# A fused attention and feed-forward kernel on 8 cores: the opening in another order

## The chip, the cores and the metric

The kernel runs on the 8 cores of one Trainium2 chip, one batch entry of the input on each, with no exchange between them. The metric is the device time of the slowest core in microseconds. Cores 0 to 3 are one die, 4 to 7 the other. An engine's name is short in the rows: PE is TensorE (PEld its weight loads), DVE VectorE, ACT ScalarE, POOL GpSimd and SP SyncE, which only issues transfers; a q behind a name is that engine's queue.

## The reference, cut to what matters

```python
B, S, HIDDEN, HEADS, HEAD_DIM = 8, 512, 256, 32, 8
x = hidden_states                                  # fp32
h = layernorm(x)
q, k, v = h @ wq.T, h @ wk.T, h @ wv.T             # 32 heads of 8
scores = q @ k.T / sqrt(HEAD_DIM) + rel_bias       # [512, 512] per head
x = x + (softmax(scores) @ v) @ wo.T
g = layernorm(x)
gate, up = split(g @ ternary(w_gate_up).T)         # 2 * 1024
x = x + rms_norm(silu(gate) * up) @ ternary(w_proj).T
```

The bias depends only on the distance of two positions, clipped at 63 on either side. ternary() replaces each group of 64 weights by -1, 0 or 1 times the mean of their magnitudes.

## The kernel before, in words

A core holds 512 rows of x. Its 32 heads are worked on in 16 *units* of two heads; two units make a *group* of four heads. A unit has 8 *tiles* of scores (4 blocks of 128 queries by 2 heads), each 128x512 and one bank of PSUM. Three banks (0 to 2) turn in a rotation over the tiles; between tiles the rotation also holds, for some units, the transposed maxima ("max") and the sums of weight groups ("sum"). A turn can start only when the turn three before it has been read.

For precision q and k are written as three bf16 parts each. The projections come out in four *chunks* of 128 rows, each with the q and k of two groups. ScalarE writes the first part (`head`), VectorE the other two (L543 to L547). The parts go to DRAM (`parts_scr`) and from there as operand rows into `q_op` and `k_op`, 9 combinations of parts by 8 elements, 72 rows, by `load_queries` and `load_keys`. The buffers have four slots, one per group. The rows from 64 up of a slot hold in part what is the same for all heads (far and key rows, the "static" rows, L489), which the loads partly overwrite. They serve the far part of the bias.

For each tile VectorE adds the bias and takes the row maxima (L728). POOL splits the maxima of a unit into bf16 parts (L698 to L701), TensorE transposes them (L814), ScalarE copies them out (L753) and SP puts them as rows into `q_op` (L655). Then for each unit and each block of 128 keys comes a *step*: `shifted` (L829) computes the transposed scores less their maxima, `near` (L838) adds the near part of the bias, ScalarE takes the exponential (L769), and `values` (L859) multiplies with v. `tensor_order` writes down the whole sequence of TensorE; the table `AHEAD` says how many tiles are issued before each step. ScalarE runs through the same list, and VectorE through the tiles.

Beside it the weights of the second half are quantised in 12 steps from unit 2 on: POOL loads `w_raw` (L394) after the split of a unit, ScalarE takes magnitudes and signs (L296, L297, at tile 3 of unit 2 + b), TensorE their group sums, VectorE scales and a comparison, POOL the products (L318 to L325). After the last unit the output projection, the second layer norm and the feed-forward part follow.

The opening of before: SP loads x and the weights of q and k, ScalarE's queue the rest; x is normalised and transposed; all four chunks are projected into banks 3 to 6 in one run (L608), and all are split before the first tile; the projections of v (L850) use banks 3 and 4.

## Time and profile before

| | |
|---|---|
| median of 3 runs | 225.5 us (223.56, 225.5, 233.23) |
| the profiled execution | 223.9 us, span 222.0 us |
| spans of the cores | 216.0 to 222.0 us |
| PE busy | 190.0 us, 86% |
| DVE busy | 154.6 us, 70% |
| ACT busy | 108.5 us, 49% |
| POOL busy | 98.3 us, 44% |
| chain that ended last | PE 61%, DVE 20%, ACT 8%, DMA 4%, issue 3% |

The rows are of core 2, the slowest of this execution. "Busy" is a share of the whole span, which has several stages with different limits. The last maximum of a tile ends at 155 us; the exponentials and values run on until 177, and the feed-forward part to the end.

### The profile page before, as it was taken

The numbers are of one execution on the slowest core, as the hardware profiler recorded it, in microseconds if no ns is written. First come the engines' busy times: TensorE is split into PE (matmuls) and PEld (weight loads), VectorE is DVE, ScalarE is ACT, GpSimd is POOL, SyncE is SP. The second block draws the span as 40 slices with busy tenths as digits, with TensorE's granted clock in tenths as the row PEclk, the third lists the DMA queues.
The fourth block names the chain that finished last, engine by engine and source line by source line (L and its number), as shares of the span: only waits on it lengthen the run. The fifth ranks groups of instructions, "written<-read, shape, count | busy, mean of one in ns | idle before, by whom it ended". The sixth has DMA issues, their size and how long they took to land.

```text
span 222.0 us, 3874 instructions; the slowest of 8 cores (216.0 to 222.0 us)
## 1 busy us (share of the span) xinstructions
PE 190.0 (86%) x1356; PEld 78.6 (35%) x1356; DVE 154.6 (70%) x400; ACT 108.5 (49%) x171; POOL 98.3 (44%) x162
## 2 busy tenths in 40 slices
PE   2589568998989869988988988988899887999993
PEld 0454321221222212322222222222122155888882
DVE  0878599885868887989889889887600669721421
ACT  3023310235245745777667767656478633453440
POOL 3316001320376784898669669667100002343341
PEclk9999975555579988999999999999699979999999
DMA  5542430368032350440230220100201000000101
GB/s 113 147 30 63 144 149 0 99 197 248 6 96 87 106 170 18 148 153 21 70 106 8 89 94 1 57 19 0 73 3 54 21 0 0 0 4 0 49 3 47
DMA packets 8209, 14.94 MB, mean 67 GB/s; under 512 B 1428, under 2 KB 4605, under 8 KB 8189
## 3 DMA queue, kind: packets, MB, share of 16 engines
q1 hardware_dynamic: 6445, 10.37, 15.5%
q0 software_dynamic: 944, 3.41, 5.0%
q10 hardware_dynamic: 800, 0.91, 1.7%
q8 instruction: 11, 0.18, 0.3%
...
## 4 chain that ended last, share of the span: by engine, by line
PE 61%; DVE 20%; ACT 8%; DMA 4%; issue 3%; ACTq 1%; POOL 1%; POOLq 0%; DVEq 0%
PE ps L859 12%; PE ps L829 11%; PE ps L809 11%; DVE ps L728 10%; PE ps L1160 6%; PE ps L1173 6%; PE ps L838 5%; DVE w_over L313 4%; ACT probs L769 4%; DMA eyes<-in_eyes 3%; PE ps L1138 2%; PE ps L596 2%; PE ps L814 1%; DMA parts_scr<-split 1%; DVE w_scale L308 1%
## 5 line engine op out<-in xcount | busy, mean ns | idle before, releaser
L728 DVE CUSTOM_DVE_ANT_0 ps<-ps,toep 128x512 f32<-128x512 f32 x128 | 85.6, 712 | 16.7 <-PE ps L809 16.3
L769 ACT ACTIVATE probs<-ps 128x1024 f32<-128x1024 f32 x64 | 65.0, 1023 | 39.3 <-PE ps L838 38.9
L809 PE MATMUL ps<-k_op,q_op 72*128 72x512 bf16 x128 | 54.1, 444 | 2.9 <-DVE row_max L728 2.0
L829 PE MATMUL ps<-q_op,k_op 123*128 123x512 bf16 x128 | 42.8, 419 | 1.3 <-ACT probs L769 1.3
L859 PE MATMUL ps<-probs,v_st 128*16 128x512 f32 x256 | 36.7, 641 | 0.4 <-ACT probs L769 0.4
L809 PEld LDWEIGHTS ps<-k_op,q_op 72*128 72x128 bf16 x128 | 12.6, 102 | 49.6 <-DVE row_max L728 32.7
L698 POOL CAST max_parts<-row_max 128x8 bf16<-128x8 f32 x16 | 3.1, 191 | 52.8 <-DVE row_max L728 52.8
L838 PE MATMUL ps<-near_t,hot 96*32 96x160 bf16 (+2 forms) x512 | 21.9, 245 | 0.0
L728 DVE DVE_READ_ACCUMULATOR2_ANT row_max<- 128x1 f32 x128 | 17.7, 138 | 0.0
L1032 DVE TENSOR_TENSOR probs<-probs,ps 128x256 f32<-128x256 f32 x16 | 6.7, 419 | 15.5 <-PE ps L1160 13.9
L838 PEld LDWEIGHTS ps<-near_t,hot 96*32 96x32 bf16 x512 | 8.0, 96 | 26.4 <-issue 26.4
L990 DVE RECIPROCAL sums_T<-sums_T 96x128 f32<-96x128 f32 (+1 forms) x5 | 7.1, 1424 | 14.5 <-DMA sums_T<-ctx_scr 14.5
L1160 PE MATMUL ps<-xnT,w_guT 128*128 128x256 f16 x128 | 16.4, 273 | 0.7 <-ACT xnT L1083 0.7
L324 POOL TENSOR_TENSOR w_dif<-w_dif,w_over 128x512 bf16<-128x512 bf16 x12 | 16.5, 1374 | 0.9
L1173 PE MATMUL ps<-w_pT,probs 128*128 128x256 f32 x64 | 16.7, 383 | 0.0
L829 PEld LDWEIGHTS ps<-q_op,k_op 123*128 123x128 bf16 x128 | 10.8, 101 | 15.9 <-ACT probs L769 4.7
L959 POOL TENSOR_TENSOR rstd<-var_eps,consts 128x1 f32<-128x1 f32 x4 | 2.4, 588 | 31.0 <-DVE var_eps L1011 31.0
L313 DVE SCALAR_TENSOR_TENSOR w_over<-w_scale,w_abs 128x512 bf16<-128x512 bf16 x12 | 15.5, 1292 | 0.0
L319 POOL TENSOR_TENSOR w_dif<-w_abs,w_dif 128x512 bf16<-128x512 bf16 x12 | 14.5, 1211 | 0.9
L978 POOL TENSOR_TENSOR probs<-probs 128x256 f32<-128x256 f32 x12 | 8.7, 726 | 13.1 <-ACT probs L1101 13.1
L318 POOL TENSOR_TENSOR w_dif<-w_scale,w_abs 128x512 bf16<-128x512 bf16 x12 | 13.9, 1162 | 0.1
L1160 PEld LDWEIGHTS ps<-xnT,w_guT 128*128 128x128 bf16 x128 | 12.4, 98 | 3.8 <-ACT xnT L1083 0.8
...
## 6 DMA issues: line engine op xcount, KB each, us to landing
...
```

Source lines behind the costliest of these rows:

```text
L313: nc.vector.scalar_tensor_tensor(out=w_over[:, b % 2], in0=w_scale[:, b % 2], scalar=0.5 + 2.0 ** -9, in1=w_abs[:, b % MAG_BUFS], op0=ALU. ...
L318: chain.link(nc.gpsimd.tensor_tensor(w_dif[:], w_scale[:, b % 2], w_abs[:, b % MAG_BUFS], ALU.subtract))
L319: chain.link(nc.gpsimd.tensor_tensor(w_dif[:], w_abs[:, b % MAG_BUFS], w_dif[:], ALU.add))
L324: chain.link(nc.gpsimd.tensor_tensor(w_dif[:], w_dif[:], w_over[:, b % 2], ALU.mult))
L728: nc.vector.tensor_tensor_reduce(out=ps[:, bank, :], in0=ps[:, bank, :], in1=toep[:, P * qt:P * qt + S][:, ::-1], scale=1.0, scalar=-3.0e3 ...
L769: nc.scalar.activation(probs[:, kt % 2, 2 * pair:2 * pair + 2, :], ps[:, bank:bank + 2, :], ACT.Exp).then_inc(exp_done, 1)
L809: nc.tensor.matmul(ps[:, bank_of("tile", u, i), :], q_op[0:QK_ROWS, head, P * qt:P * qt + P], k_op[0:QK_ROWS, head, :], start=True, stop=T ...
L829: last = nc.tensor.matmul(ps[:, SHIFT_BANK + 2 * pair + s, :], k_op[0:ALL_ROWS, head, P * kt:P * kt + P], q_op[0:ALL_ROWS, head, :], start ...
L838: last = nc.tensor.matmul(ps[32 * j:32 * j + 32, SHIFT_BANK + 2 * (u % 2) + s, lo:hi], hot[:], near_t[:, off:off + hi - lo], start=False, ...
L859: last = nc.tensor.matmul(ps[32 * h:32 * h + VW, CTX_BANK, :], v_st[:, kt, GH * g + h, :], probs[:, kt % 2, h, :], start=(kt == 0), stop=( ...
L1160: last = nc.tensor.matmul(ps[:, banks[n % 2], 0:HALF_S], w_guT[:, i % C, first:first + P], x_T[:, i, cols], start=(i == 0), stop=(i == 2 * ...
L1173: last = nc.tensor.matmul(ps[:, DOWN[half][v], 0:D], hidden_T[n % 3][:, P * v:P * v + P], w_pT[:, j, :], start=(j == 0), stop=(j == NF - 1 ...
```

## The change

- Units 0 and 1, the first group, no longer take their scores from `q_op` and `k_op`. The host hands over a matrix `w0_t` with the weights of these four heads spread so that each head's 8 columns start at a multiple of 32. TensorE projects q and k of the group with it in fp32 into banks 4 and 5, ScalarE and VectorE copy them to `qk0`, and a tile is one fp32 matmul of 8 rows, at partitions 0, 32, 64 or 96.
- Only chunk 0 is projected and split before the first tile. Chunks 1 to 3 are turns of the score banks, at tiles (2,2), (4,4) and (6,4). ScalarE's `head` and VectorE's `parts_of` are at the same places.
- The static rows of slots 0 and 1 stay with VectorE; those of slots 2 and 3 are copied by POOL (`last_static`) after the split of unit 1 and ahead of the first load of `w_raw`.
- Max 1 moves from tile (2,3) to tile (2,6), max 0 from (1,3) to (1,2).
- Two of the four tiles of v are projected before the first scores, two between the tiles of unit 0 and 1, in banks 6, 4, 5, 6. The memset of the context bank is gone.
- `warm` and `fill` matmuls on a tile of zeros are added: 16 in the opening, 7 between the first tiles, 4 in the first steps. The old warm-up matmuls on x go.
- The transfers are dealt out anew: both halves of x on SP, `wqk` after the first half has landed, then `w0`; the trip of `ext` through DRAM and the load of `wv` on ScalarE's queue; the loads of group 2 and 3 on SP in four parts.

ScalarE, around the magnitudes of the first quantisation step (w_abs, w_sgn), with the copies of the maxima (max_rows). Before:

```order
L769 ACTIVATE probs<-ps 128x1024 [waits st_done]
L753 CAST max_rows<-ps 24x128 [waits maxT_done]
L296 ACTIVATE w_abs<-w_raw 128x512 [waits raw_in0]
L297 ACTIVATE w_sgn<-w_raw 128x512
L769 ACTIVATE probs<-ps 128x1024 [waits st_done] x2
```

And now:

```order
L585 ACTIVATE split<-ps,gains 128x512 [waits qk_done]
L818 ACTIVATE probs<-ps 128x1024 [waits st_done]
L314 ACTIVATE w_abs<-w_raw 128x512 [waits raw_in0]
L315 ACTIVATE w_sgn<-w_raw 128x512
L802 CAST max_rows<-ps 24x128 [waits maxT_done]
L818 ACTIVATE probs<-ps 128x1024 [waits st_done] x2
```

The copy of max 1 stood ahead of the magnitudes and stands behind them; the head of chunk 1 is new there.

POOL, between the split of unit 1's maxima and that of unit 2. Before:

```order
L701 TENSOR_TENSOR max_parts<-max_rest,max_parts 128x8 [waits pool_own]
L394 DMA w_raw<-in_w_gu 128x2x512
L698 CAST max_parts<-row_max 128x8 [waits maxT_done,s_maxed]
L699 TENSOR_TENSOR max_rest<-row_max,max_parts 128x8 [waits pool_own]
L700 CAST max_parts<-max_rest 128x8 [waits pool_own]
```

And now:

```order
L747 TENSOR_TENSOR max_parts<-max_rest,max_parts 128x8 [waits pool_own]
L506 COPY q_op<-far_row 64x2048 [waits far_rows_set,key_row_set,maxp_ready]
L506 COPY k_op<-key_row 64x2048 [waits static_set]
L506 COPY q_op<-far_row 64x2048 [waits static_set]
L506 COPY k_op<-key_row 64x2048 [waits static_set]
L417 DMA w_raw<-in_w_gu 128x2x512 [waits static_set]
L744 CAST max_parts<-row_max 128x8 [waits maxT_done,s_maxed]
```

Four copies have come in ahead of the load.

SP, from the first rows of maxima to the loads of group 3 (L655 and L696 are the rows of maxima, L252 and L270 queries, L263 and L281 keys, L399 and L422 parts to DRAM). Before:

```order
L655 DMA q_op<-max_rows 3x8x128 [waits maxr_ready]
L252 DMA q_op<-parts_scr 24x1x2048 [waits parts_out2,far_rows_set]
L252 DMA q_op<-parts_scr 24x1x2048 x2
L263 DMA k_op<-parts_scr 24x1x2048 x3
L655 DMA q_op<-max_rows 3x8x128 [waits maxr_ready]
L252 DMA q_op<-parts_scr 24x1x2048 x3
L263 DMA k_op<-parts_scr 24x1x2048 x3
```

And now:

```order
L696 DMA q_op<-max_rows 3x8x128 [waits maxr_ready] x2
L422 DMA parts_scr<-split 128x3x512 [waits parts_ready]
L270 DMA q_op<-parts_scr 24x1x2048 [waits parts_out2,static_set]
L270 DMA q_op<-parts_scr 24x1x2048 x2
L696 DMA q_op<-max_rows 3x8x128 [waits maxr_ready]
L281 DMA k_op<-parts_scr 24x1x2048 x3
L696 DMA q_op<-max_rows 3x8x128 [waits maxr_ready]
L270 DMA q_op<-parts_scr 24x1x2048 x3
L281 DMA k_op<-parts_scr 24x1x2048 x3
```

The keys of group 2 (first L281 here) stand behind the rows of max 2, and the queries of group 2 behind those of max 1 and the store of chunk 1.

The diff at its core:

```diff
-MAX_AT = (3, 3) + (6,) * (NP - 2)
+MAX_AT = (2,) + (6,) * (NP - 1)
+CHUNK_AT = {(2, 2): 1, (4, 4): 2, (6, 4): 3}
+FILL_STEPS = 4
...
         order.append(("shifted", u, kt))
+        if step < FILL_STEPS:
+            order.append(("fill", 0, 0))
...
-    for t in range(T):
-        order.append(("project_v", t, 0))
+    order += [("project_v", 0, 0), ("project_v", 1, 0), ("fill", 0, 0)]
+    for n in range(2, 18, 2):
+        tiles(n)
+        order.append({8: ("project_v", 2, 0), 10: ("project_v", 3, 0)}.get(n, ("fill", 0, 0)))
...
+FIRST_BANKS = (4, 5)
+V_BANKS = (6, 4, 5, 6)
...
     def sync(sp):
         load_x(sp, 0)
-        sp.dma_start(fixed_sb[STATIC], fixed).then_inc(fixed_in, 16)
+        load_x(sp, 1)
+        sp.wait_ge(d["x_in"][0], 16)
         sp.dma_start(d["wqk"][:], wqk_t.rearrange("(c p) n -> p c n", p=P)).then_inc(qk_w_in, 16)
+        sp.dma_start(d["w0"][:], w0_t.rearrange("(c p) n -> p c n", p=P)).then_inc(first_w_in, 16)
...
     def sync_later(sp, part):
 
         if part == 0:
-            sp.wait_ge(d["far_rows_set"], 4)
+            sp.wait_ge(d["parts_ready"], 2)
+            parts_to_dram(sp, 2, 2)
+            sp.wait_ge(d["static_set"], 4)
             sp.wait_ge(parts_out[2], 16)
             load_queries(sp, d, 2)
+        elif part == 1:
             load_keys(sp, d, 2)
-        else:
+        elif part == 2:
             load_queries(sp, d, 3)
             load_keys(sp, d, 3)
-            sp.wait_ge(d["parts_ready"], 4)
-            parts_to_dram(sp, 4, 2)
-            parts_to_dram(sp, 6, 2)
+        else:
+            sp.wait_ge(d["parts_ready"], part)
+            parts_to_dram(sp, 2 * part - 2, 2)
...
+    def last_static(pool):
+        pool.wait_ge(d["maxp_ready"], 2)
+        pool.wait_ge(key_row_set, 1)
+        pool.wait_ge(d["far_rows_set"], 1)
+        for n, (op, row, slot) in enumerate(((q_op, far_row, 2), (k_op, key_row, 2), (q_op, far_row, 3),
+                                             (k_op, key_row, 3))):
+            copy_rows(nc.gpsimd, op, row, slot).then_inc(d["static_set"], 1)
+            pool.wait_ge(d["static_set"], n + 1)
...
         act.wait_ge(ext_done, 1)
         nc.scalar.copy(ext[:], ps[0:1, EXT_BANK, 0:EXT]).then_inc(ext_ready, 1)
+        act.wait_ge(ext_ready, 1)
+        act.dma_start(ext_scr, ext[:]).then_inc(ext_out, 16)
+        act.wait_ge(ext_out, 16)
+        act.dma_start(toep[:, SIDE:SIDE + SKEW], bass.AP(ext_scr.tensor, 0, [[1, P], [1, SKEW]])).then_inc(toep_in, 16)
+        act.dma_start(near_f[:], bass.AP(ext_scr.tensor, NEAR0, [[0, PARTS], [1, 32], [1, NEAR]])).then_inc(near_in, 16)
+        act.dma_start(d["wv"][:], wv_t.rearrange("(c p) n -> p c n", p=P)).then_inc(d["v_w_in"], 16)
...
     def tensor(pe):
+        def warm_up(n):
+            for _ in range(WARM_UP[n]):
+                nc.tensor.matmul(ps[:, WARM_BANK, :], warm[:, 0:P], warm[:], start=True, stop=True)
...
+        pe.wait_ge(xT_copied, 2)
         pe.wait_ge(qk_w_in, 16)
-        pe.wait_ge(xT_copied, 2)
-        for a in range(4):
-            for c in range(C):
-                last = nc.tensor.matmul(ps[:, QK_BANK + a, :], d["wqk"][:, c, P * a:P * a + P],
-                                        xnT[:, c, :], start=(c == 0), stop=(c == C - 1))
-            last.then_inc(qk_done, 1)
+        project_chunk(pe, 0)
+        pe.wait_ge(first_w_in, 16)
+        for n in range(2):
+            project(pe, d["w0"][:, :, P * n:P * n + P], FIRST_BANKS[n]).then_inc(first_done, 1)
...
+        max_in_rows(1)
         d["sync_later"](sp, 0)
-        max_in_rows(1)
-        d["sync_later"](sp, 1)
         for g in range(NG):
+            if g in (1, 3):
+                d["sync_later"](sp, 3 + g // 2)
...
             if g + 1 < NG:
                 max_in_rows(2 * g + 2)
+            if g == 0:
+                d["sync_later"](sp, 1)
...
             split_max(u)
+            if u == 1:
+                d["last_static"](pool)
             if u in RAW_AFTER:
                 d["load_raw"](pool, RAW_AFTER[u])
...
+                if (u, i) in CHUNK_AT:
+                    d["parts_of"](dve, chain, CHUNK_AT[u, i])
...
         def scores(u, i):
             qt, head = i // 2, place(u, i % 2)
+            if u < 2:
+                rows = slice(32 * head, 32 * head + HD)
+                nc.tensor.matmul(ps[:, bank_of("tile", u, i), :], d["qk0"][rows, 0, P * qt:P * qt + P],
+                                 d["qk0"][rows, 1, :], start=True, stop=True).then_inc(s_done, 1)
+                return
...
+        def fill():
+
+            nc.tensor.matmul(ps[:, CTX_BANK, :], d["idle"][:, 0:P], d["idle"][:], start=True, stop=True)
```

## Rows read from the trace of the kernel before

**Rows 1.** The page, costliest groups: operation, shapes, count, busy us, mean ns, idle before.

```profile
L728 DVE CUSTOM_DVE_ANT_0 ps<-ps,toep 128x512 f32<-128x512 f32 x128 | 85.6, 712 | 16.7 <-PE ps L809 16.3
```

**Rows 2.** Windows of core 2: stretch, length, busy us (count) by engine, clock, DMA.

```profile
4.00:8.00 4.00, 0.09 (x1) 0.09 (x1) 1.95 (x5) 0.70 (x2) 0.00 (x0) 1.00 0.80 197
36.00:40.00 4.00, 3.29 (x8) 0.64 (x7) 3.81 (x13) 0.26 (x1) 0.79 (x4) 0.50 0.01 2
...
60.00:64.00 4.00, 4.00 (x22) 1.04 (x22) 2.24 (x6) 2.06 (x3) 3.82 (x4) 0.50 0.43 131
...
82.00:90.00 8.00, 7.87 (x57) 1.95 (x49) 5.91 (x15) 5.06 (x6) 4.53 (x8) 0.83 0.22 68
...
114.00:122.00 8.00, 7.26 (x68) 2.22 (x67) 7.38 (x19) 5.39 (x7) 5.73 (x9) 1.00 0.09 29
```

**Rows 3.** Timeline of the opening: start us, length us, engine, line, operation, count.

```profile
2.46 0.46 ACTq L557 DMA_DIRECT2D wv<-in_wv_t  x1
...
8.88 0.36 SPq L415 DMA_DIRECT2D toep<-ext_scr  x1
...
9.28 0.84 SPq L416 DMA_DIRECT2D near_f<-ext_scr  x1
...
13.76 0.59 ACT L564 COPY xnT<-ps 128x512 f32<-128x512 f32 x1 [0.59 <-PE ps L601]
...
14.49 7.11 PE L608 MATMUL ps<-xnT,wqk 128*128 128x512 f32 x16 [0.77 <-ACT xnT L564]
...
16.48 0.69 ACT L570 ACTIVATE split<-ps,gains 128x512 bf16<-128x512 f32 x1 [2.14 <-PE ps L608]
...
17.20 0.75 DVE L543 SCALAR_TENSOR_TENSOR rest<-ps,gains,split 128x512 f32<-128x512 f32 x1 [1.53 <-ACT split L570]
...
18.55 0.85 DVE L547 TENSOR_TENSOR split<-rest,split 128x512 bf16<-128x512 f32 x1
...
21.43 1.94 PE L850 MATMUL ps<-wv,xnT 128*128 128x256 f32 x8
...
30.96 0.63 DVE L728 CUSTOM_DVE_ANT_0 ps<-ps,toep 128x512 f32<-128x512 f32 x1
```

**Rows 4.** Timeline of POOL: first operation of a unit's split (units 1 to 4, 15).

```profile
41.74 0.19 POOL L698 CAST max_parts<-row_max 128x8 bf16<-128x8 f32 x1 [4.40 <-DVE row_max L728]
...
48.53 0.19 POOL L698 CAST max_parts<-row_max 128x8 bf16<-128x8 f32 x1 [4.90 <-DVE row_max L728]
...
58.69 0.18 POOL L698 CAST max_parts<-row_max 128x8 bf16<-128x8 f32 x1 [8.49 <-DVE row_max L728]
...
67.89 0.19 POOL L698 CAST max_parts<-row_max 128x8 bf16<-128x8 f32 x1 [2.31 <-DVE row_max L728]
...
155.36 0.19 POOL L698 CAST max_parts<-row_max 128x8 bf16<-128x8 f32 x1 [1.05 <-DVE row_max L728]
```

**Rows 5.** Timeline of PE: four value matmuls in four column groups.

```profile
71.08 1.09 PE L859 MATMUL ps<-probs,v_st 128*16 128x512 f32 x8
```

**Rows 6.** Timelines of POOL and DVE: what lies nearest to a static copy on POOL.

```profile
0.78 1.80 POOL L447 MEMSET v_st<- 128x2048 f32 x1
...
10.33 0.28 POOL L454 CAST id<-eyes 128x128 f16<-128x128 f32 x1
...
60.38 1.17 POOL L318 TENSOR_TENSOR w_dif<-w_scale,w_abs 128x512 bf16<-128x512 bf16 x1
...
21.29 0.69 DVE L489 COPY k_op<-key_row 64x2048 bf16<-64x2048 bf16 x1
```

**Rows 7.** Timeline of ACT: the first magnitudes, and the copy of max 2.

```profile
47.41 0.63 ACT L296 ACTIVATE w_abs<-w_raw 128x512 bf16<-128x512 f32 x1 [3.72 <-DMA w_raw<-in_w_gu]
...
55.82 0.26 ACT L753 CAST max_rows<-ps 24x128 bf16<-24x128 f32 x1 [1.84 <-PE ps L814]
```

**Rows 8.** Timeline of SP's queue: keys of group 2, rows of max 1.

```profile
41.09 2.04 SPq L263 DMA_DIRECT2D k_op<-parts_scr  x3
...
43.72 0.77 SPq L655 DMA_DIRECT2D q_op<-max_rows  x1
```

More of the change, by code:

```diff
@@ new lines, in vector, with head @@
+        copy_rows(nc.vector, k_op, key_row, 0).then_inc(d["key_rows_set"], 1)
+        copy_rows(nc.vector, q_op, far_row, 0).then_inc(d["far_rows_set"], 1)
+        parts_of(dve, chain, 0)
+        dve.wait_ge(first_done, 2)
+        nc.vector.tensor_copy(d["qk0"][:, 1, :], ps[:, FIRST_BANKS[1], :]).then_inc(d["qk0_ready"], 1)
+        copy_rows(nc.vector, k_op, key_row, 1).then_inc(d["key_rows_set"], 1)
+        copy_rows(nc.vector, q_op, far_row, 1).then_inc(d["far_rows_set"], 1)
+    def head(act, a):
+        act.wait_ge(qk_done, a + 1)
+        if a == 0:
+            act.wait_ge(gains_set, 1)
+        nc.scalar.activation(split[:, a, 0, :], ps[:, chunk_bank(a), :], ACT.Identity, scale=gains[:, 0:1]
+                             ).then_inc(head_part, 1)
@@ L581, in scalar, with project, project_chunk @@
         side(SIDE + SKEW, SIDE + SKEW - 1)
-        act.wait_ge(parts_out[0], 16)
-        load_keys(act, d, 0)
-        head(2)
-        head(3)
-    def tensor(pe):
+    def project(pe, w, bank):
+        for c in range(C):
+            last = nc.tensor.matmul(ps[:, bank, :], w[:, c, :], xnT[:, c, :], start=(c == 0), stop=(c == C - 1))
+        return last
+    def project_chunk(pe, a):
+        project(pe, d["wqk"][:, :, P * a:P * a + P], chunk_bank(a)).then_inc(qk_done, 1)
+    def tensor(pe):
+        def warm_up(n):
+            for _ in range(WARM_UP[n]):
+                nc.tensor.matmul(ps[:, WARM_BANK, :], warm[:, 0:P], warm[:], start=True, stop=True)
+        pe.wait_ge(warm_set, 1)
+        warm_up(0)
         pe.wait_ge(rel_in, 16)
@@ L590, in tensor @@
         nc.tensor.matmul(ps[:, EXT_BANK, 0:EXT], eighths[:], rel_sb[:], start=True, stop=True).then_inc(ext_done, 1)
+        warm_up(1)
         pe.wait_ge(eyes_in, 16)
         for half in range(2):
-            pe.wait_ge(d["x_in"][half], 16)
-            for n in range(WARM_UP[half]):
-                nc.tensor.matmul(ps[:, WARM_BANK, 0:D], d["id32"], x_sb[:, T // 2 * half, :], start=True, stop=True)
             pe.wait_ge(xn_ready, half + 1)
```

150 lines of the change are left out of this document (81 added, 69 removed).

## The prediction

> **What bounds the kernel now.** I read the page first, then the table of windows, then the opening in order of time, then the queues one by one. The group of the page with the row maxima shows 128 of them at 712 ns [rows 1]; they start every 0.65 us when nothing is late, and no tile of scores is free before its maximum is taken. So VectorE paces the middle of the program. The windows show when TensorE can keep up: in a steady stretch the clock is 1.00 and VectorE is busy 7.38 of 8 us, while from 36 to 64 us the clock is 0.50, the lower of its two levels [rows 2]. Before that the first maximum starts only at 30.96 us [rows 3]: the chain there is projections, splitting, a trip through DRAM, loads. POOL's split of the maxima, one per unit of 8 tiles, is a milestone of each unit: 41.74, 48.53, 58.69, 67.89 and at last 155.36 us [rows 4]. Unit 3 takes 10.16 us and unit 4 9.20; the twelve units from 58.69 to 155.36 take 8.06 on the mean. What follows the last one does not change with this edit.
>
> All sums are against this profiled execution, 223.9 us with its span of 222.0. It lies 0.7% under the median shown, 225.5, and near the lowest run, so I forecast on its scale. I call 2%, or 4.5 us, the least difference that counts, which is about what a measurement of this kernel can tell.
>
> **The opening, gain.** The copies of the transposed x ended at 14.35 (second one 13.76 + 0.59) and the projection began at 14.49. Now x loads first and fixed_sb no longer holds VectorE, so the transposes come earlier and another thing is last: ScalarE's queue now waits for the landing of ext_scr and issues three loads before the copies. In the rows that landing freed the queue at 8.88, and the three issues cost 0.36, 0.84 and 0.46 [rows 3]: 10.6. Two copies of 0.59 give 11.8, the projection starts at 11.9, 2.6 us earlier. Then TensorE has chunk 0 and the two fp32 matrices for units 0 and 1, three pairs at 7.11 / 4 = 1.78: 17.2. VectorE's side is in time: head at 16.48 - 14.49 = 1.99 after the start plus 0.69, parts 2.2 (17.20 to 19.40 [rows 3]), so 16.8, then the copy of k and two of 0.61 each at 19.3. Two tiles of V cost 1.94 [rows 3], so 19.2, and a first fp32 score of 0.89 (7.11 / 8) and 0.2 of latency (1.99 - 1.78) starts the maxima at 20.2 instead of 30.96. No store, no load by SP is left in that chain. Gain 10.7 us.
>
> **The first 16 tiles.** They now take fp32 passes of 0.89 rather than one bf16 pass. I let two tiles in different row groups overlap, as the four column groups of the values do (four fp32 matmuls of 512 columns, 8 records, in 1.09 us [rows 5], where one alone has 0.89). With three banks and a fill after each pair this gives about 1.4 us a pair, where VectorE needs 1.3; a tile of V costs 0.97 and leaves 0.9 idle on VectorE; the turn of max 0, followed by the other tile of V and an fp32 score, leaves 1.2. Sum 16 x 0.65 + 0.7 (pairs) + 0.9 + 1.2 = 13.2. Unit 1 ends at 33.4 instead of 41.74. The gain is 8.3 us here. Bounds: 10.4 (nothing shows) and 17 (all tiles in sequence).
>
> **Chunk 1 in the turns.** After two tiles of unit 2 VectorE waits for 1.78 of TensorE and 0.69 of ScalarE less its two tiles, and then works 2.2: unit 2 takes 5.2 + 1.3 + 2.1 = 8.6 where it took 6.8.
>
> **What moved behind it, loss.** Three queues are reordered, and each holds a wait that the rows of before do not have.
> POOL: the four static copies of slots 2 and 3 (64x2048 each) now stand between the split of unit 1 and the first load of w_raw. Their price on POOL is in no row. VectorE does one in 0.61 to 0.69 [rows 6], the low bound. From POOL's rows, a one-input cast takes 0.28 for 128 columns, a memset of 2048 takes 1.80, and a two-input bf16 operation 1.17 for 512 columns [rows 6], which would be 4.5 for 2048, the high bound. I take 1.9, near the memset, which writes as many columns, plus 0.1 for the semaphore between them: 8.0 for four.
> ScalarE: max 1 has moved behind the magnitudes of step 0, which wait for that load. In the rows w_abs started 47.41 - 41.74 = 5.7 after the split began, and the engine had already waited 3.72 for it [rows 7], at no cost to the tiles, because the maxima were copied before. Now the copy of max 1 comes at 5.7 + 8.0 + 1.05 (w_abs and w_sgn) + 0.26 = 15.0 after the end of unit 1. Tile (3,0) uses the bank of max 1. It would be wanted at 8.6; it is ready at 15.4. That is a stall of 6.8 us of VectorE, and it puts the start of unit 3 at 48.8, where it was 48.5. The whole gain is spent there.
> TensorE has nothing to do meanwhile either. I therefore take the low clock for what comes next, as in unit 3 of before: 10.2 us, plus 1.0 because shifted (1,0) needs max 1's rows, which land some 2 us after their issue. Unit 3 ends at 60.0.
> SP: the keys of group 2 are issued behind the rows of max 2, where they used to be issued at 41.09 [rows 8]. Max 2 was copied 7.3 us after the start of unit 3 (55.82 [rows 7]); now at 57.1 with that extra 1.0. Then 0.26, 0.77 for the rows, 2.04 for three key loads [rows 8] and 2 to 3 to land: 62.4, and with the matmul 62.8, against 60.0 where VectorE wants tile (4,0). That wait is 2.8 us, between 1 and 6 (the queries too wait for a store that is issued only after max 1). Unit 4 starts at 62.8 instead of 58.7: 4.1 us behind, nearly all of it from the queues.
>
> **Chunks 2 and 3.** Each puts 1.78 on TensorE, 0.69 on ScalarE and 2.1 on VectorE into a unit where VectorE was busy 7.38 of 8. I take 2.0 each, between 1.4 (what does not fit in the idle 0.6) and 3.5 (as chunk 1). Sum 4.0. The fills (0.21 to 0.43 each) end before this and cost nothing where TensorE waits.
>
> **Sum.** -10.7 (opening) + 2.4 (16 tiles) + 1.8 (chunk 1) + 6.8 (ahead of unit 3) + 1.0 (unit 3) + 2.8 (ahead of unit 4) + 4.0 (chunks 2, 3) = +8.1, so 232.0 us.
>
> One weighing with the notes. The rows of POOL gave me 1.9 for a copy. The Trainium skill (GPSIMD Engine Reference, Key points) has VectorE about twice as fast for elementwise work; an estimate by that page is 1.4 a copy, 2.2 us less for the four, and 229.8. No row here shows this copy.
>
> **Rivals.** First, *the opening is slower than I count* (0.14): fp32 scores in two row groups do not overlap, or the clock falls during them. In sequence the 16 tiles are 16 x 0.89 with the V tiles and fills, 17.0: 3.8 more, 235.8. With the clock at 0.50 for them, up to 8 more: 240. For it: no row shows row groups side by side, and the clock fell before in just such a sparse stretch. Against it: the fills. The Trainium skill (TensorEngine Tiling, Key Properties) has tiles work independently but a change of tiling mode drain the engine, and each fill is such a change; at the latency of 0.2 for each of a dozen changes that would be 2 us, an estimate.
>
> Second, *POOL's copies are quick* (0.12). At 1.0 each, 3.6 us of the stall go, 228.4, about the border of 2%.
>
> Third, *the clock* (0.12), the case that is not slower. Units 3, 4 and 6 of before lose to the low clock: 2.1 and 1.1 us over the mean unit for the first two, and about as much again for a lapse between 82 and 90 us. If fills, denser work and the early start keep 1.00 from 33 us on, that is 5 to 6 us: 226.5. It decides if TensorE's idle stretch at 42 to 48 us does not lower the clock; for it speaks that idle time before 7.9 us left the clock at 1.00, against it that units 3 and 4 ran at 0.50 with TensorE never idle.
>
> Fourth, *both of these* (0.14), with a wait for the keys near 1: 3.6 and 5.5 and 1.8 come off: 221, and if a chunk costs 1.4 and the opening's copies run sooner, 217. That I have missed some cover for the stalls is in this case too.
>
> **How the numbers follow.** My forecast has 0.48; its own range is 228 to 236. Slower by over 2% (above 228.4): 0.44 of it, and the 0.14 of the first rival, and a little of the second: 0.60. Faster (under 219.4): 0.14, from the fourth and the lower end of the third. The rest, 0.26, is within 2%. The range reaches from the middle of the fourth case into the second half of the first: 219 to 239.
>
> **What would show it.** In the profile after: the first row maximum near 20 us (right if 19 to 22); the split of unit 1 near 33; four POOL copies near 1.9 each ahead of the first w_raw; ScalarE's w_abs waiting some 10 us for it, and VectorE idle 6 to 7 us ahead of tile (3,0); a second gap of 1 to 6 us ahead of (4,0) ended by a load of k_op; the last split at about 163.5 instead of 155.36. The forecast is wrong if the first tile of unit 3 starts before 45 us, or if the clock is 1.00 from there on.

## The result and the profile after

The changed kernel takes 250.25 us, the median of 5 runs (248.99 to 252.04). The ratio to the kernel before is 1.1145, with a 95% interval of 1.1074 to 1.1216: slower, by more than three times what was forecast. (Executions in which one die had a lower clock are left out of this and every later ratio; of the kernel before they took up to 233.6 us.) The profiled execution took 250.39 us, with spans of 239.3 to 248.5; core 1 is the slowest and is shown here.

The page of the changed kernel: busy times, TensorE's clock in 40 slices of 6.2 us, and the groups that answer to [rows 1].

```profile
PE 208.6 (84%) x1397; PEld 83.5 (34%) x1397; DVE 155.1 (62%) x397; ACT 109.1 (44%) x172; POOL 106.7 (43%) x166
...
PEclk9999555685575699979999999999988999999999
...
L778 DVE CUSTOM_DVE_ANT_0 ps<-ps,toep 128x512 f32<-128x512 f32 x128 | 86.2, 710 | 41.4 <-PE ps L870 29.1
...
L865 PE MATMUL ps<-qk 8*128 8x512 f32 x32 | 16.1, 1012 | 0.0
```

The maxima cost what they did, 710 ns each, but VectorE was idle 41.4 us ahead of them where it was 16.7 [rows 1]. VectorE's busy time is the same within 0.5 us (155.1 for 154.6), so the loss of 26.5 us is idle time of the pacing engine. The clock row shows its low level from the fifth slice on, 25 us into the program.

The timeline of POOL gives the milestones, as [rows 4] did: the first operation of the split of units 0 to 4 and 15.

```profile
30.45 0.19 POOL L744 CAST max_parts<-row_max 128x8 bf16<-128x8 f32 x1 [8.98 <-DVE row_max L778]
...
44.45 0.19 POOL L744 CAST max_parts<-row_max 128x8 bf16<-128x8 f32 x1 [12.99 <-DVE row_max L778]
...
58.02 0.18 POOL L744 CAST max_parts<-row_max 128x8 bf16<-128x8 f32 x1 [3.43 <-DVE row_max L778]
...
74.96 0.18 POOL L744 CAST max_parts<-row_max 128x8 bf16<-128x8 f32 x1 [15.27 <-DVE row_max L778]
...
91.92 0.19 POOL L744 CAST max_parts<-row_max 128x8 bf16<-128x8 f32 x1 [10.43 <-DVE row_max L778]
...
182.99 0.19 POOL L744 CAST max_parts<-row_max 128x8 bf16<-128x8 f32 x1 [1.06 <-DVE row_max L778]
```

With the first maximum at 21.85 this is the ledger, by stretches between such milestones:

| stretch | before | forecast | after | after - before |
|---|---|---|---|---|
| to the first maximum | 30.96 | 20.2 | 21.85 | -9.1 |
| units 0 and 1 | 10.78 | 13.2 | 22.60 | +11.8 |
| unit 2 | 6.79 | 8.6 | 13.57 | +6.8 |
| unit 3, with the wait ahead of it | 10.16 | 18.0 | 16.94 | +6.8 |
| unit 4, with the wait ahead of it and chunk 2 | 9.20 | 14.0 | 16.96 | +7.8 |
| units 5 and 6, with chunk 3 | 18.10 | 20.1 | 21.74 | +3.6 |
| units 7 to 15 | 69.37 | 69.4 | 69.33 | 0 |

The forecasts for units 3 and 4 are 10.16 + 6.8 + 1.0 and 9.20 + 2.8 + 2.0: chunk 2 is a turn of unit 4, chunk 3 one of unit 6, each forecast at 2.0. The sum is +27.6 us at the last split, 182.99 against 155.36; the tail is 1.1 shorter. All of the gain and loss lies in the first seven units.

**Units 0 and 1: TensorE's clock.** Windows of core 1 (columns as in [rows 2]: stretch, length, busy time and count of PE, PEld, DVE, ACT, POOL, clock, DMA), and the timeline of PE around the fall:

```profile
20.00:24.00 4.00, 4.00 (x14) 1.32 (x12) 3.10 (x9) 0.52 (x2) 1.30 (x5) 0.98 0.47 134
24.00:28.00 4.00, 4.00 (x9) 1.48 (x9) 2.04 (x6) 0.00 (x0) 0.00 (x0) 0.50 0.51 168
32.00:36.00 4.00, 4.00 (x11) 1.78 (x9) 1.41 (x4) 0.63 (x2) 0.00 (x0) 0.50 0.01 2
44.00:48.00 4.00, 4.00 (x8) 1.65 (x6) 1.79 (x6) 0.00 (x0) 3.20 (x6) 0.53 0.00 0
48.00:52.00 4.00, 2.07 (x15) 0.53 (x13) 2.72 (x3) 1.60 (x2) 3.88 (x3) 1.00 0.00 0
...
20.69 1.13 PE L865 MATMUL ps<-qk 8*128 8x512 f32 x4
...
24.25 2.08 PE L865 MATMUL ps<-qk 8*128 8x512 f32 x4
...
45.41 3.05 PE L620 MATMUL ps<-xnT,wqk 128*128 128x512 f32 x4
```

A pair of score tiles (4 records) takes 1.13 us at the clock's high level and 2.08 at the low one. TensorE is busy 4.00 of 4 us in each window up to 48 us, and still the clock falls to 0.50 at 24 us, soon after the 8-row tiles have taken the place of the projections. From 28 to 44 us it is 0.50 on all eight cores. It comes back after chunk 1's full-height matmuls at 45.41, which themselves still take 3.05 us where 1.78 was forecast. An estimate from these rows: seven pairs at 0.95 more each, and two tiles of V at 2.08 us for about 0.95 each in the opening, make 8.9, against the 9.4 us by which these units exceed the forecast.

**Unit 2: POOL beside VectorE.** Timeline of DVE on chunk 0, in the opening; of DVE and POOL in chunk 1's turn; then the first w_raw, the magnitudes and the first tile of unit 3:

```profile
16.93 0.43 DVE L516 CAST split<-rest 128x512 bf16<-128x512 f32 x1
...
17.39 0.86 DVE L517 TENSOR_TENSOR split<-rest,split 128x512 bf16<-128x512 f32 x1
...
49.21 0.75 DVE L513 SCALAR_TENSOR_TENSOR rest<-ps,gains,split 128x512 f32<-128x512 f32 x1 [2.47 <-ACT split L585]
49.42 1.89 POOL L506 COPY q_op<-far_row 64x2048 bf16<-64x2048 bf16 x1
50.00 1.59 DVE L516 CAST split<-rest 128x512 bf16<-128x512 f32 x1
...
51.37 1.97 POOL L506 COPY k_op<-key_row 64x2048 bf16<-64x2048 bf16 x1
51.62 2.26 DVE L517 TENSOR_TENSOR split<-rest,split 128x512 bf16<-128x512 f32 x1
53.65 0.94 POOL L417 DMA_DIRECT2D w_raw<-in_w_gu  x1 [0.31 <-POOL k_op L506]
...
58.49 0.63 ACT L314 ACTIVATE w_abs<-w_raw 128x512 bf16<-128x512 f32 x1 [8.39 <-DMA w_raw<-in_w_gu]
...
59.84 0.61 PE L870 MATMUL ps<-k_op,q_op 72*128 72x512 bf16 x1 [2.68 <-ACT max_rows L802]
```

The same two operations on chunk 0, with POOL idle, take 0.43 (L516) and 0.86 (L517). Beside the static copies they take 1.59 and 2.26: 2.6 us more. They end 0.28 and 0.54 us after the copy during which they began (49.42 + 1.89 = 51.31, and 51.37 + 1.97 = 53.34). The Trainium skill (SBUF — State Buffer, Who interferes with whom) says that VectorE and GpSimd share one port pair under an exclusive lock, held for a whole instruction; by that rule the wait is for the rest of the copy, and the trace agrees. So do the later kernels: L516 began at other points of the copy in c2_bf16_scores, c3_fill_ones, c4_fill_x3 and q4_keys_first, took 0.87 to 1.67 us, and each time ended 0.28 or 0.29 us after it. Not every VectorE operation waits: L513 and the row maxima, which read PSUM, took 0.75 and 0.70 to 0.73 us beside these copies, as elsewhere.

**Units 3 and 4: rows and keys.** The timeline of TensorE and SP at three waits: the rows of max 1, the issue of the rows of max 2 and of the keys behind it, and tile (4,0).

```profile
59.81 0.74 SPq L696 DMA_DIRECT2D q_op<-max_rows  x1
...
64.07 1.03 PE L892 MATMUL ps<-q_op,k_op 123*128 123x512 bf16 x2 [3.63 <-DMA q_op<-max_rows]
...
72.84 0.77 SPq L696 DMA_DIRECT2D q_op<-max_rows  x1
...
73.65 2.04 SPq L281 DMA_DIRECT2D k_op<-parts_scr  x3
...
78.88 0.59 PE L870 MATMUL ps<-k_op,q_op 72*128 72x512 bf16 x1 [4.59 <-DMA k_op<-parts_scr]
```

The rows of max 1 took 4.3 us from issue to use, beside w_raw's 512 KB. The last of the three key loads ends its issue at 75.69, and the matmul waits 3.2 us more.

### The profile page after: what moved, and what is told of

Read it like the earlier page. It is cut to its first block, busy times and chain, and to the rows that moved or that the text cites. A ratio compares the mean times of both kernels' runs of the same rounds, so it can differ in the third digit from the quotient of the medians.

```text
span 248.5 us, 3960 instructions; the slowest of 8 cores (239.3 to 248.5 us)
## 1 busy us (share of the span) xinstructions
PE 208.6 (84%) x1397; PEld 83.5 (34%) x1397; DVE 155.1 (62%) x397; ACT 109.1 (44%) x172; POOL 106.7 (43%) x166
## 4 chain that ended last, share of the span: by engine, by line
PE 58%; DVE 14%; DMA 10%; ACT 7%; POOL 4%; issue 3%; SPq 3%; POOLq 0%; DVEq 0%; ACTq 0%
PE ps L925 10%; PE ps L892 8%; PE ps L870 6%; PE ps L865 6%; PE ps L1233 6%; DVE ps L778 5%; PE ps L1246 5%; DMA k_op<-parts_scr 4%; PE ps L901 4%; PE ps L620 4%; ACT probs L818 3%; DMA x_sb<-in_x 2%; PE ps L916 2%; DVE w_over L331 2%; DMA w_raw<-in_w_gu 2%
## 5 line engine op out<-in xcount | busy, mean ns | idle before, releaser
L778 DVE CUSTOM_DVE_ANT_0 ps<-ps,toep 128x512 f32<-128x512 f32 x128 | 86.2, 710 | 41.4 <-PE ps L870 29.1
L870 PE MATMUL ps<-k_op,q_op 72*128 72x512 bf16 x112 | 45.5, 416 | 12.7 <-DMA k_op<-parts_scr 6.2
L892 PE MATMUL ps<-q_op,k_op 123*128 123x512 bf16 x128 | 41.5, 408 | 5.7 <-DMA q_op<-max_rows 3.6
L870 PEld LDWEIGHTS ps<-k_op,q_op 72*128 72x128 bf16 x112 | 10.8, 99 | 53.4 <-DVE row_max L778 24.8
L1246 PE MATMUL ps<-w_pT,probs 128*128 128x256 f32 x64 | 16.7, 383 | 0.0
L865 PE MATMUL ps<-qk 8*128 8x512 f32 x32 | 16.1, 1012 | 0.0
L331 DVE SCALAR_TENSOR_TENSOR w_over<-w_scale,w_abs 128x512 bf16<-128x512 bf16 x12 | 14.5, 1212 | 0.0
```

Of the source, the lines that this page charges most:

```text
L331: nc.vector.scalar_tensor_tensor(out=w_over[:, b % 2], in0=w_scale[:, b % 2], scalar=0.5 + 2.0 ** -9, in1=w_abs[:, b % MAG_BUFS], op0=ALU. ...
L778: nc.vector.tensor_tensor_reduce(out=ps[:, bank, :], in0=ps[:, bank, :], in1=toep[:, P * qt:P * qt + S][:, ::-1], scale=1.0, scalar=-3.0e3 ...
L865: nc.tensor.matmul(ps[:, bank_of("tile", u, i), :], d["qk0"][rows, 0, P * qt:P * qt + P], d["qk0"][rows, 1, :], start=True, stop=True).the ...
L870: nc.tensor.matmul(ps[:, bank_of("tile", u, i), :], q_op[0:QK_ROWS, head, P * qt:P * qt + P], k_op[0:QK_ROWS, head, :], start=True, stop=T ...
L892: last = nc.tensor.matmul(ps[:, SHIFT_BANK + 2 * pair + s, :], k_op[0:ALL_ROWS, head, P * kt:P * kt + P], q_op[0:ALL_ROWS, head, :], start ...
L1246: last = nc.tensor.matmul(ps[:, DOWN[half][v], 0:D], hidden_T[n % 3][:, P * v:P * v + P], w_pT[:, j, :], start=(j == 0), stop=(j == NF - 1 ...
```

## The experiments

The first ten kernels ran once each. What they gain is counted from the 250.39 us of the changed kernel, which itself took 248.99 to 252.04, so a difference of 2 us or less in a whole time says little, and the stretches say more. From f4_chunk1_bf16 on each kernel has several runs and an interval. Times of stretches are of the slowest core of each, where nothing else is said.

### The clock in units 0 and 1

Scores in fp32 over all 128 rows, with zeros in the rows of the other heads:

```diff
-nc.tensor.matmul(ps[:, bank_of("tile", u, i), :], d["qk0"][rows, 0, P * qt:P * qt + P],
-                 d["qk0"][rows, 1, :], start=True, stop=True)
+nc.tensor.matmul(ps[:, bank_of("tile", u, i), :], d["q_pad"][:, head, P * qt:P * qt + P],
+                 d["qk0"][:, 1, :], start=True, stop=True)
```

> Units 0 and 1 take their fp32 scores over all 128 rows: q of a head stands alone in a tile of zeros, so the result is the same and each matmul uses the whole height of the array, but two heads no longer run side by side. Theory A (the clock falls at 24 us because scores of 8 rows use little of the array, although TensorE is never idle): the clock stays 1.00 to the end of unit 1; 16 tiles of 0.88 in sequence, 6 fills of 0.22 and 1.9 of V are 17.3 us, so the split of unit 1 starts near 39 us (44.45 in the changed kernel) and the time falls by 4 to 6 us from 250. Rival B (the clock falls for fp32 work, or for something outside these matmuls): it falls again to 0.50, the 16 tiles take 16 x 1.72 and more, 33 us, the split of unit 1 starts near 55, and the time rises to about 260.

Measured: 241.61 us, 8.8 less. Its windows on core 4, and a pair of tiles:

```profile
24.00:28.00 4.00, 4.00 (x13) 2.15 (x12) 3.11 (x10) 0.00 (x0) 0.00 (x0) 1.00 0.52 172
...
32.00:36.00 4.00, 4.00 (x12) 1.79 (x11) 3.17 (x9) 0.00 (x0) 0.00 (x0) 1.00 0.01 4
...
25.26 1.88 PE L871 MATMUL ps<-qk,q_pad 128*128 128x512 f32 x4
```

The clock stays at 1.00. The two tiles of a pair now run one after the other, 1.88 us, which is more than 1.13 and less than 2.08. Units 0 and 1 take 16.86 instead of 22.60, and all eight cores show 1.00 up to 40 us. Unit 2 gains 1.9 more, as chunk 1 finds the clock high. The columns, the passes and the busy share are the same. Two things changed together: the height of the matmul, and that two heads no longer run side by side in row groups. No run has fp32 tiles of 8 rows one after the other, so the two are not fully separated; in the next kernel, though, several 8-row tiles stand alone (the starts at 20.24, 20.92 and 22.23 us), and the clock falls; as TensorE has idle time there too, this is a hint and no proof.

q and k of the two units in bf16, still 8 rows (their low bits are left out of these maxima):

```diff
-d["qk0"] = sb("qk0", [P, 2, S])
+d["qk0"] = sb("qk0", [P, 2, S], BF16)
```

> qk0 is bf16 instead of fp32: a score tile of units 0 and 1 is one pass of 512 columns; this leaves out the low bits of q and k in their maxima. Theory A: the clock falls again near 24 us or before, since the scores are now even less work, but a tile costs 0.43 at the low clock, so VectorE with its 0.65 paces: units 0 and 1 take 12 to 14 us instead of 22.6, the split of unit 1 starts at 33 to 36, and of the time 8 to 10 us go: 241. Rival (the low clock is a matter of the fp32 passes): the clock stays at 1.00, with the same time for these units. If the waits of the queues later eat the gain, the time falls by less than 4.

Measured: 240.32 us. Windows of core 6:

```profile
24.00:28.00 4.00, 2.82 (x10) 1.64 (x11) 2.83 (x10) 0.63 (x2) 0.78 (x4) 0.60 0.50 141
28.00:32.00 4.00, 4.00 (x11) 0.96 (x9) 2.44 (x7) 0.37 (x1) 0.00 (x0) 0.50 0.17 52
```

The clock falls all the same, so it does not take fp32 passes for that, though TensorE is less busy here before the fall. One pass is short enough even at the low level: units 0 and 1 take 13.57.

Fills on ones instead of zeros:

```diff
-nc.vector.memset(warm[:], 0.0)
+nc.vector.memset(warm[:], 1.0)
```

> The filling and warming matmuls work on ones instead of zeros, nothing else. Theory A (the array is too sparsely used by 8-row scores): no change beyond 1 us, the clock falls again to 0.50 near 24 us. Rival C (matmuls on zeros do not hold the clock up, those on other data would): the clock stays at 1.00 through units 0 and 1, the split of unit 1 starts at 33 to 36 instead of 44.45, the time falls by 8 to 10 us to about 241.

Measured: 247.67 us. The clock falls as in the changed kernel (0.84 from 20 to 24, then 0.50), and units 0 and 1 take 22.42. That the fills multiply zeros is not the cause. The 2.7 us less come from an earlier first maximum (20.48) and from units 4 to 6, where the cores of the changed kernel differ by as much among themselves.

Three fills wherever there was one:

```diff
-nc.tensor.matmul(ps[:, CTX_BANK, :], d["idle"][:, 0:P], d["idle"][:], start=True, stop=True)
+for _ in range(3):
+    nc.tensor.matmul(ps[:, CTX_BANK, :], d["idle"][:, 0:P], d["idle"][:], start=True, stop=True)
```

> Three filling matmuls at each place instead of one. Theory A: the full array is in use for 0.65 of each 1.75 us of a pair; if that is enough the clock holds at 1.00 and the split of unit 1 starts near 37.5, time 244; if it is not, each place costs 1.3 at the low clock and the split of unit 1 starts at 50 to 52, time 256. A theory by which the share of time that TensorE is busy matters, whatever it does, has no room for a change of the clock here, since the queue was full before: it forecasts the second.

Measured: 251.29 us. Windows of core 5, and one turn of fills and tiles:

```profile
24.00:28.00 4.00, 4.00 (x16) 1.32 (x15) 3.04 (x9) 0.00 (x0) 0.00 (x0) 1.00 0.44 151
28.00:32.00 4.00, 4.00 (x10) 1.68 (x8) 2.45 (x8) 0.00 (x0) 0.00 (x0) 0.52 0.41 129
...
25.84 0.82 PE L933 MATMUL ps<-warm 128*128 128x512 bf16 x3
26.59 1.13 PE L865 MATMUL ps<-qk 8*128 8x512 f32 x4
```

On this core the fall comes 4 us later than on core 1 of the changed kernel, though its first maximum too is 2.1 us later (23.93), and it is as deep. By 28 us four cores had fallen and four had not, and units 0 and 1 take from 19.58 to 25.38 us by core. From 32 to 36 us the clock is 0.50 on all eight: three full-height fills for each pair of 8-row tiles delayed the fall on some cores and did not hold the clock. The time lies between the 244 and the 256 of the two expectations.

### The four queues

The load of w_raw ahead of POOL's copies:

```diff
+            if u in RAW_AFTER:
+                d["load_raw"](pool, RAW_AFTER[u])
             if u == 1:
                 d["last_static"](pool)
-            if u in RAW_AFTER:
-                d["load_raw"](pool, RAW_AFTER[u])
```

> POOL issues the first load of w_raw before its four static copies instead of behind them. If ScalarE's wait for w_raw is what holds max 1 and so tile (3,0) and the rows for shifted (1,0): w_abs starts some 6 us after the split of unit 1 (14.0 in the changed kernel), the waits of 2.7 ahead of tile (3,0) and of 3.6 ahead of shifted (1,0) go, unit 3 takes 10 to 12 us instead of 16.9, and the time falls by 5 to 7 from 250. The two slow VectorE operations of chunk 1 (1.59 and 2.26 us) and the wait for keys ahead of (4,0) stay. Rival (the store of chunk 1 and its loads behind the rows of max 1 bound unit 3 and 4): the waits reappear ahead of (4,0), and the time falls by less than 2.

Measured: 242.67 us. Max 1 is copied in time and the wait ahead of tile (3,0) is gone; unit 3 takes 10.84 instead of 16.94. Unit 2 still takes 12.67, L517 still 2.26 beside a copy, and the wait for the keys ahead of tile (4,0) is there as before, 4.82. L516 began 0.09 us ahead of a copy here: it took 0.43, and the copy 2.08 for 1.89, so the wait falls on whichever comes second.

Max 1 at its old place, (2,3):

```diff
-MAX_AT = (2,) + (6,) * (NP - 1)
+MAX_AT = (2, 3) + (6,) * (NP - 2)
```

> Max 1 goes back to tile (2,3), where the list has it before the magnitudes, so that its copy does not wait for w_raw; POOL's copies stay ahead of the load. If the copy of max 1 behind the magnitudes is the mechanism, this alone frees tile (3,0) and SP (the rows of max 1 leave at about 47 us instead of 59.8), although ScalarE still stands 8 us in its wait for w_raw: time down by 4 to 7. Rival (ScalarE's standing itself, which holds the exponentials of steps 1 and 2, is the loss): the step chain starts no earlier than w_abs, the wait moves to shifted (1,1) and the sums of step 0, and the time falls by less than 2.

Measured: 245.39 us. Timeline of ACT and PE:

```profile
48.99 0.24 ACT L802 CAST max_rows<-ps 24x128 bf16<-24x128 f32 x1
...
59.41 0.63 ACT L314 ACTIVATE w_abs<-w_raw 128x512 bf16<-128x512 f32 x1 [10.18 <-DMA w_raw<-in_w_gu]
...
60.19 0.58 PE L319 MATMUL ps<-w_abs,grp_ones 128*128 128x512 bf16 x1 [3.47 <-ACT w_abs L314]
```

The maxima are out 10 us earlier, but the wait of ScalarE for w_raw now holds TensorE 3.47 us at the group sums: unit 3 takes 13.97. So about half of the loss in unit 3 was the order on ScalarE, and the other half is the late load itself.

The four static copies on VectorE, in the opening:

```diff
+        copy_rows(nc.vector, q_op, far_row, 2).then_inc(d["static_set"], 1)
+        copy_rows(nc.vector, k_op, key_row, 2).then_inc(d["static_set"], 1)
+        copy_rows(nc.vector, q_op, far_row, 3).then_inc(d["static_set"], 1)
...
+        copy_rows(nc.vector, k_op, key_row, 3).then_inc(d["static_set"], 1)
...
-            if u == 1:
-                d["last_static"](pool)
```

> The four static copies of slots 2 and 3 go back to VectorE, three of them where it waits for the head of chunk 0, one before the first maximum. If POOL's copies slow VectorE's work on chunk 1 by sharing a path to memory: its cast and its subtraction take 0.43 and 0.69 to 0.86 again instead of 1.59 and 2.26, which is 2.6 us of unit 2; the opening gets longer by 0.6. With the load of w_raw 8 us earlier too, the time falls by 8 to 10. Rival (those two operations are slow for another reason, such as the transposed scores running beside them): unit 2 stays at 13.6 and the time falls by 5 to 6 as with the load moved alone.

Measured: 239.46 us, 10.9 less. VectorE in chunk 1's turn:

```profile
49.88 0.43 DVE L516 CAST split<-rest 128x512 bf16<-128x512 f32 x1
50.12 0.63 ACT L314 ACTIVATE w_abs<-w_raw 128x512 bf16<-128x512 f32 x1
50.35 0.69 DVE L517 TENSOR_TENSOR split<-rest,split 128x512 bf16<-128x512 f32 x1
```

L516 and L517 are back at 0.43 and 0.69, unit 2 takes 10.16 (3.4 less), unit 3 11.18 (5.8 less), and w_raw is there before ScalarE asks. The first maximum came at 21.78, no later than the 21.85 of the changed kernel's slowest core: on VectorE, four copies of 0.69 were hidden in the opening.

The keys of group 2 ahead of the rows of max 2 on SP:

```diff
         d["sync_later"](sp, 0)
+        d["sync_later"](sp, 1)
...
-            if g == 0:
-                d["sync_later"](sp, 1)
```

> SP issues the keys of group 2 right behind its queries, ahead of the rows of max 2. If their place behind max 2 is what tile (4,0) waits for (4.6 us, until 78.9): the wait goes and the time falls by 3.5 to 5. Rival (the queries of group 2 or the speed of the loads bound it, as they are all issued only after max 1): the keys land at about the same time, as their issue moves from 75 to 69, and under 2 us are gained.

Measured: 246.43 us. The keys are issued right behind the queries and ahead of the rows of max 2, which leave at 70.86:

```profile
65.42 2.04 SPq L281 DMA_DIRECT2D k_op<-parts_scr  x3
```

The wait of 4.59 ahead of tile (4,0) is gone and unit 4 takes 10.97 instead of 16.96, on every core. Unit 7 gives 2.4 of this back (9.67 for 7.23).

### Together

> Three edits together: the four static copies on VectorE instead of POOL, the maximum of unit 1 three tiles into unit 2 instead of six, and the keys of group 2 ahead of the rows of the maxima of units 1 and 2 on SP. The opening is as in the changed kernel, so the clock still falls to 0.50 for units 0 and 1. If the stalls of the keys and the POOL contention are separate terms, their gains add: -11 (static copies alone) and -4 (keys alone), about 235 us. If they hide one another (each only lets the next one show), about 239. Nothing here can give less than 231, since the 11.8 us of the opening under the low clock stay.

Measured: 232.64 us, 17.7 less than the changed kernel. Alone the three edits gave 10.9, 4.0 and 5.0, together 19.9, so they are nearly separate terms. (The 235 us that were expected had left out what max 1 gives.) Unit 3 takes 10.05 and unit 4 10.97.

> As f1_queues, with the scores of units 0 and 1 in fp32 over all 128 rows (zeros in the rows of the other heads). Theory of the clock: the granted clock stays at 1.00 through both units, 1.9 us a pair of tiles as in c1_full_rows, so about 9 us less than f1_queues: about 226 us, level with the kernel before. If the clock's loss has been hidden behind the rows and keys, under 4 us less than f1_queues.

Measured: 228.47 us. Units 0 and 1 take 16.86 instead of 22.00, and units 2 and 3 another 4.5 less, but the whole is only 4.2 less, because units 6 and 7 of this core take 4.3 more (12.94 and 9.68 for 11.06 and 7.24), with TensorE's clock low again there (0.50 from 84 to 92 us). This lies between the two expectations, close to the second, though not for its reason: the gain of the first units was there and was lost again later.

The next two kernels project chunk 1 between the first tiles of unit 0, outside the rotation of the banks, and issue what hangs on it earlier on SP:

```diff
-CHUNK_AT = {(2, 2): 1, (4, 4): 2, (6, 4): 3}
+CHUNK_AT = {(4, 4): 2, (6, 4): 3}
+PARTS_AT = {(0, 6): 1, (4, 4): 2, (6, 4): 3}
...
-        order.append({8: ("project_v", 2, 0), 10: ("project_v", 3, 0)}.get(n, ("fill", 0, 0)))
+        order.append({4: ("chunk", 1, 0), 8: ("project_v", 2, 0), 10: ("project_v", 3, 0)}.get(n, ("fill", 0, 0)))
...
+        sp.wait_ge(d["parts_ready"], 2)
+        d["parts_to_dram"](sp, 2, 2)
         max_in_rows(0)
-        max_in_rows(1)
         d["sync_later"](sp, 0)
+        d["sync_later"](sp, 1)
+        max_in_rows(1)
+        d["sync_later"](sp, 2)
```

> As f1_queues, with q and k of the score maxima of units 0 and 1 in bf16 (8 rows, low bits left out of these two maxima), and chunk 1 projected during unit 0 instead of unit 2, with VectorE's parts of it at tile (0,6); queries and keys of chunk 1 so leave in unit 0. The clock falls for the later part of units 0 and 1 unless the 128-row matmuls of chunk 1 hold it, which c4_fill_x3 speaks against. The stall ahead of unit 4 disappears and units 2 and 3 come near 8 to 10 us: 240.3 (c2_bf16_scores) less 11 to 15 less 4 is 221 to 225 us. If the wait of chunk 1 on its half of x lands in unit 0 and holds the row maxima, 3 to 5 us more.

Measured: 227.44 us, median of 4; ratio 1.0193, interval 1.007 to 1.0317. That is above the 221 to 225 expected. Unit 2 takes 8.18, unit 3 10.22.

> As f4_chunk1_bf16, with the bf16 scores over all 128 rows. If the number of rows of the array alone held the clock in c1_full_rows, it stays at 1.00 here also and the first two units take about 16 to 18 us: 219 to 224 us. If the time in which the array is at work counts (fp32 takes four passes, bf16 one, so the array stands for much of each turn while VectorE reads), the clock falls as in f4_chunk1_bf16 and the two are within 2 us of one another.

Measured: 224.07 us, median of 10; ratio 1.0021, interval 0.9931 to 1.0111: no difference from the kernel before that the interval shows. Clock row of the page, of this kernel with 128 rows:

```profile
PEclk9999969859859975899999999999699988999999
```

and windows of core 6 of this kernel, then one of core 0, the slowest, of f4_chunk1_bf16 (with the busy time of PE alone):

```profile
24.00:28.00 4.00, 2.75 (x11) 1.17 (x9) 3.48 (x10) 1.06 (x2) 0.00 (x0) 1.00 0.49 155
28.00:32.00 4.00, 1.91 (x5) 1.34 (x6) 2.48 (x8) 0.26 (x1) 0.79 (x4) 0.76 0.47 165
...
36.00:40.00 4.00, 3.22 (x25) 1.10 (x23) 3.50 (x11) 1.28 (x2) 1.67 (x5) 1.00 0.22 66
...
36.00:40.00 4.00, 3.63 (x17) 0.50 0.41 57
```

The clock is 1.00 from 24 to 28 us with TensorE busy 2.75 of 4 us, where the changed kernel had 0.50 with 4.00 of 4. That alone does not speak for the height of the tiles, as three cores of f4_chunk1_bf16, with 8 rows, also show 1.00 there, after chunk 1's full-height matmuls. The two part later: with 8 rows the clock is 0.50 on all eight cores from 32 to 48 us, with 128 rows it is 0.64 to 1.00 from 32 to 36 and 1.00 on all eight from 36 to 40, after a dip from 28 to 32 on seven of them. That lies between the two theories: the rows held the clock for most of these units, not for all. Unit 2 takes 5.81.

Two questions were left: whether the bf16 form or the place of chunk 1 gave the last step, and where the lead of 9.5 us of the first maximum goes. Chunk 1 in unit 0 with fp32 over 128 rows:

> As f3_queues_full (fp32 over 128 rows, 228.5 us) with chunk 1 projected in unit 0. If the place of chunk 1 gave the last step: unit 2 falls to 5.5 us as in f5_chunk1_bf16_full, units 0 and 1 grow by what the projection costs TensorE there (2 us, since fp32 tiles leave it no slack), and the keys are in time: 224 to 226 us. If the bf16 form gave it, it stays at 227 to 229 us.

Measured: 226.57 us, median of 4; ratio 1.0079, interval 0.9984 to 1.0174. That lies between the two times that were expected. The place of chunk 1 takes 2.5 us off unit 2 (6.32 for the 8.84 of f3_queues_full) and adds 2.2 to units 0 and 1 (19.10 for 16.86); fp32 costs 3.3 us more than bf16 there (19.10 against 15.83). So the last step was not the place alone.

Then f5_chunk1_bf16_full and g1_chunk1_fp32 with chunk 3 in unit 8:

```diff
-CHUNK_AT = {(4, 4): 2, (6, 4): 3}
-PARTS_AT = {(0, 6): 1, (4, 4): 2, (6, 4): 3}
+CHUNK_AT = {(4, 4): 2, (8, 4): 3}
+PARTS_AT = {(0, 6): 1, (4, 4): 2, (8, 4): 3}
```

> As f5_chunk1_bf16_full with chunk 3 in the turns of unit 8 instead of unit 6. If that projection, with VectorE's parts and the fall of the clock behind them, is what units 6 and 7 lose (12.95 and 9.68 us on the slowest core against 10.10 and 7.23 before), units 6 and 7 fall to about 9 and 7.2, unit 8 grows by about 2 us, and the time falls by 3 to 4: about 219 us, which would be under the kernel before. If the weights' work on VectorE and not chunk 3 holds units 6 and 7, the time stays at 222 to 223, or rises by the 2 us of unit 8.

Measured: 223.95 us, median of 6; ratio 0.9966, interval 0.9901 to 1.0031. The 219 us that were expected did not come.

> As g1_chunk1_fp32 with chunk 3 in unit 8, so the arithmetic is that of the changed kernel throughout. By the first theory 3 to 4 us under g1_chunk1_fp32, about 221 us; by the second the same as g1_chunk1_fp32.

Measured: 227.7 us, median of 6; ratio 1.0032, interval 0.9884 to 1.018, so nothing gained over g1_chunk1_fp32. The timeline of POOL in g2_chunk3_late, splits of units 5 to 8:

```profile
73.12 0.19 POOL L753 CAST max_parts<-row_max 128x8 bf16<-128x8 f32 x1 [2.31 <-DVE row_max L785]
...
81.59 0.19 POOL L753 CAST max_parts<-row_max 128x8 bf16<-128x8 f32 x1 [1.54 <-DVE row_max L785]
...
88.82 0.19 POOL L753 CAST max_parts<-row_max 128x8 bf16<-128x8 f32 x1 [0.26 <-DVE row_max L785]
...
100.39 0.19 POOL L753 CAST max_parts<-row_max 128x8 bf16<-128x8 f32 x1 [4.60 <-DVE row_max L785]
```

Units 6 and 7 fall to 8.47 and 7.23, as the first theory had it; but unit 8 takes 11.57 where it took 7.50, 4.1 more and not 2, and on this core unit 9 another 1.6. Chunk 3 costs 4.0 to 4.9 us by core in unit 8 (11.5 to 12.4 us for 7.50); in unit 6 of f5_chunk1_bf16_full it cost 2.6 to 4.5 (11.06 to 12.95 for 8.47). None of these versions is shown to be faster than the kernel before.

## Why the prediction was wrong

The sign was right, and the size was not: +26.5 us where +8.1 was forecast, outside the range. Step by step:

- **The opening** was forecast at -10.7 and gave -9.1. The first maximum came at 21.85, inside its 19 to 22.
- **The first 16 tiles** is the step that failed most: 13.2 forecast, 22.60 measured, outside the bounds of 10.4 to 17. That two 8-row tiles run side by side was right (1.13 us a pair against 1.88 in sequence), and the 2 us for changes between fill and tile do not show (20.38, 20.69 and 21.75 follow without a gap). The bounds took the high clock for granted. The first rival named the fall and priced it at up to 8; it cost 9.4 over the forecast. I had counted the fills as evidence against it, and c4_fill_x3 shows that even three times as many do not hold the clock; c1_full_rows shows that full-height matmuls do.
- **Chunk 1** was the right mechanism with the wrong size: +1.8 forecast, +6.8 measured. The VectorE part was 2.2 and became 4.6, because POOL's copies, which I had priced only on POOL, block it (q3_static_dve: 3.4 us of unit 2). The projection was taken at the high clock, 1.78, and took 3.05 (c1_full_rows: 1.9 us of unit 2).
- **The stall ahead of (3,0)**: that tile was ready 15.4 us after the end of unit 1, exactly as worked out, and a static copy cost 1.89, as taken. The stall was 2.7 and not 6.8 only since unit 2 took so long. That unit 3 came out at 16.94 where 17.96 was forecast is in part luck: units 2 and 3 together took 30.5 us and not 26.6.
- **Unit 3's extra for the rows** was forecast at 1.0; TensorE's wait for the rows was 3.63, since the transfer landed after 4.2 us and not 2. The rest of unit 3's 16.94 us is work at the low clock behind these stalls.
- **The keys** were mis-sized too: 2.8 forecast, 4.59 measured, inside the 1 to 6; q4_keys_first takes 6.0 us off unit 4.
- **Chunks 2 and 3** together were forecast at +4.0, and gave more. Chunk 3 gave 3.65 in unit 6 and nothing in unit 5. Chunk 2 stands in unit 4, whose +7.8 is the wait of 4.59 and 3.2 besides; without the wait, in q4_keys_first, unit 4 is 1.8 over the kernel before.

Of the 18.4 us beyond the forecast, the 16 tiles are 9.4, chunk 1 5.0, unit 4 3.0, the opening 1.6 and unit 6 1.6; unit 3 and the tail came out about 1 us lower each. The step that failed first is thus the clock that was granted in units 0 and 1, and next what POOL's copies do to VectorE. Undoing the queue edits gives 17.7 us back (f1_queues), full-height scores 4.2 more (f3_queues_full), and chunk 1's place with bf16 the rest of the way to level. The terms were added as independent; but the low clock of the first units reached into chunk 1, POOL's copies delayed w_raw and VectorE at once, and what unit 2 lost came off the stall behind it.

What stays open: whether the height of the tiles or their running side by side lets the clock fall; why it falls again around units 5 to 7 on some cores and not on others of the same run (g1_chunk1_fp32's cores differ by up to 6.3 us at the last split), and what share of the 2.6 to 4.9 us of a late chunk is that.
